# Two more tables looked up in the first two chunks, and the order of work around chunk 1

**Trace summary.** The page is one execution under the profiler, slowest core; times in us unless marked ns, Lnnn a source line. Parts: engine busy times, 40 slices in busy tenths (PEclk is TensorE's granted clock), DMA queues, the critical chain, the costliest instruction groups (busy, mean ns, idle before and its releaser), DMA issues.

```text
span 370.8 us, 14362 instructions
## 1 busy us (share of the span) xinstructions
PE 336.0 (91%) x6276; PEld 312.1 (84%) x6276; DVE 253.0 (68%) x743; ACT 173.2 (47%) x292; POOL 251.6 (68%) x267
## 2 busy tenths in 40 slices
PE   3767559978999999999999999999999999999697
PEld 2766549977889998899889988999889998999685
DVE  5999835887269953898179944997189846981132
ACT  6755232644436553554345552555345442655314
POOL 5777777777777777777777777777777777740020
PEclk9999988998999999999999999999999999999999
DMA  7866632663226522552216522542235422620130
GB/s 206 229 178 173 187 107 54 208 188 90 67 59 211 141 62 69 188 141 79 71 53 225 136 54 68 203 129 80 74 120 167 125 63 59 213 62 4 77 109 0
DMA packets 35066, 43.86 MB, mean 118 GB/s; under 512 B 16934, under 2 KB 27064, under 8 KB 35004
## 3 DMA queue, kind: packets, MB, share of 16 engines
q1 hardware_dynamic: 22636, 25.07, 21.0%
q0 software_dynamic: 8320, 16.92, 17.6%
q10 hardware_dynamic: 4048, 0.97, 1.2%
HBM read 32.39 MB, written 10.53 MB: 116 GB/s over the span
## 4 chain that ended last, share of the span: by engine, by line
PE 76%; POOL 8%; issue 6%; DMA 4%; ACT 2%; SPq 2%; DVE 1%; ACTq 0%
PE Fps L639 32%; PE Gps L662 15%; PE Lps L682 9%; POOL X L353 8%; PE Fps L649 6%; PE Mps L695 4%; PE Lps L677 4%; PE Mps L700 2%; SPq L258 2%; PE Gps L801 1%; DMA Z<-late 1%; PE Mps L708 1%; DMA wraw<-in_w_pairs_dram 1%; DMA wraw<-in_w_dram 1%; DMA X<-in_tbl_dram,idx 1%
## 5 line engine op out<-in xcount | busy, mean ns | idle before, releaser
L353 POOL DMA_INDIRECT X<-in_tbl_dram,idx x256 | 248.4, 970 | 79.7 <-issue 76.5
L524 DVE TENSOR_SCALAR onehot<-lidx,rows 125x256 fp32r<-125x256 f16 x640 | 200.6, 387 | 17.3 <-PE Fps L639 14.9
L639 PE MATMUL Fps<-onehot,tbl 125*128 125x256 f32 x1280 | 177.3, 293 | 11.9 <-ACT XT L380 7.0
L639 PEld LDWEIGHTS Fps<-onehot,tbl 125*128 125x128 f32 x1280 | 162.0, 195 | 17.6 <-ACT XT L380 8.2
L373 ACT ACTIVATE XT<-Fps 128x256 f32<-128x256 f32 x80 | 53.5, 713 | 60.6 <-PE Fps L639 59.7
L662 PE MATMUL Gps<-XT 128*32 128x27 f32 x4096 | 56.5, 197 | 7.5 <-issue 6.0
L662 PEld LDWEIGHTS Gps<-XT 128*32 128x32 f32 x4096 | 46.9, 111 | 18.6 <-issue 8.4
L380 ACT ACTIVATE XT<-Fps 128x512 f32<-128x512 f32 x64 | 47.8, 747 | 5.0 <-PE Fps L649 5.0
L395 ACT ACTIVATE late<-Gps 128x432 f32<-128x432 f32 x32 | 30.4, 949 | 36.0 <-PE Gps L662 35.7
L649 PE MATMUL Fps<-ident,X 128*128 128x128 f32 x256 | 38.9, 274 | 7.4 <-DMA X<-in_tbl_dram,idx 5.6
L555 DVE TENSOR_TENSOR H1R<-late,H1R 128x256 fp32r<-128x256 f32 x32 | 13.7, 428 | 44.3 <-ACT late L407 41.9
(11 more groups left out here) (61 smaller groups left out, 137.2 us busy)
## 6 DMA issues: line engine op xcount, KB each, us to landing
Z<-late SPq DMA_DIRECT2D x8, 864.0 KB
late<-in_lookup_tables_dram SPq DMA_DIRECT2D x10, 448.0 KB
X<-in_tbl_dram,idx POOLq DMA_INDIRECT x256
Z<-late SPq DMA_DIRECT2D x8, 416.0 KB
lidx<-ids_dram SPq DMA_DIRECT2D x7, 384.0 KB, 4.2
lidx<-ids_dram SPq DMA_DIRECT2D x7, 256.0 KB, 3.3
late<-Z SPq DMA_DIRECT2D x60, 29.2 KB
D<-in_dense_dram SPq DMA_DIRECT2D x8, 128.0 KB
```

Of the source, the lines that this page charges most:

```text
L353: pool.indirect_dma_start(X[:, i % XGROUPS, n, :], None, a[f"tbl_{GATHERED[s]}"], bass.IndirectOffsetOnAxis(idx[:, c * TILES + h, s:s + 1], 0)
L524: last = dve.tensor_scalar(onehot[u % ONEHOTS][:, k, :], lidx[0:VP, u, :], rows[:, k:k + 1], None, ALU.is_equal)
L639: last = pe.matmul(Fps[:, fill_bank(fill), 0:CHUNK], tbl[:, u, part, k, :], onehot[u % ONEHOTS][:, k, :], start=(k == 0 and part == 0), st ...
```

**Old kernel.**

- time, median of 3 runs (lowest to highest): 372.2 us (370.37 to 373.75)
- the profiled execution: its time, its span: 372.62 us, 370.8 us
- busy share of the span: PE, DVE, ACT, POOL: 91%, 68%, 47%, 68%
- an indirect gather on POOL (256 of them), then idle ("issue"): 0.97 us, then 0.30 us
- ACT's eviction of a lookup, of a group of four transposes: 0.713 us, 0.747 us
- PE busy in 0-60 us, in 80-90 us, in 150-340 us: 37.93, 6.94, 187.70 us
- granted clock in 50-60 us, in 80-90 us, later: 0.66, 0.83, 1.00

**Computes.**

```python
e = jnp.stack([tbl_0[ids[:, 0]], ..., tbl_25[ids[:, 25]]], axis=1)          # 2048 x 26 x 128, fp32
combined = jnp.concatenate([dense_output[:, None, :], e], axis=1)           # 27 features
interactions = jnp.einsum('bfd,bgd->bfg', combined, combined)
iu, ju = jnp.triu_indices(27, k=1)
z = jnp.concatenate([dense_output, interactions[:, iu, ju]], axis=1)        # 128 + 351
h = jnp.concatenate([z, dense_output], axis=1)                              # 607
h = jnp.maximum(h @ W_top1 + b_top1, 0.0)                                   # 512
h = jnp.maximum(h @ W_top2 + b_top2, 0.0)                                   # 256
y = h @ W_top3
```

**Change tried.**

- `EXTRA`: tables 19 and 21 are looked up in chunks 0 and 1 as well (twelve lookups instead of ten; the halves of their tables lie in `W2` and `H1R`, free until then) and gathered from chunk 2 on. GpSimd issues 28 gathers instead of 32 in each of the first two chunks.
- Chunk 0's one-hot matrices compare with a constant k in place of a column of `rows`; the first row of each partition is subtracted when ScalarE spreads the indices.
- Six lookups of chunk 1 (two before) stand among and behind chunk 0's products; three of them use the PSUM banks of layers 1 and 2. Chunk 1's transposes come later in turn.
- The last third of layer 1's pair weights is loaded ahead of chunk 0's pack; layer 2's weights are split among layer 1 of chunk 0 instead of ahead of it, and TensorE waits for them only at layer 2.
- The matmuls run while the last chunk's products come back (`WARMING`) are 26 instead of 40.

```diff
+EXTRA = [19, 21]
+FIRST_CHUNKS = 2
+UA = U + len(EXTRA)
...
+AHEAD = 2
+AHEAD_IN_1 = 6
+SPARE = {3: "L0", 4: "L1", 5: "M"}
...
+def order(c):
+    if c == 0:
+        return list(range(UA))
+    if c < FIRST_CHUNKS:
+        return [0, 1, 2, 3] + list(range(U, UA)) + list(range(4, U))
+    return list(range(U))
...
+TRANSPOSES = {0: {4: [(0, 0)], 5: [(0, 1)], 6: [(0, 2)], 7: [(0, 3)], 8: [(1, 0)], 9: [(1, 1)], 10: [(1, 2)], 11: [(1, 3)]},
+              1: {6: [(0, 0)], 7: [(0, 1)], 8: [(0, 2)], 9: [(0, 3), (1, 0)], 10: [(1, 1), (1, 2)], 11: [(1, 3)]},
+              2: {2: [(0, 0)], 3: [(0, 1)], 4: [(0, 2)], 5: [(0, 3)], 6: [(1, 0)], 7: [(1, 1)], 8: [(1, 2)], 9: [(1, 3)]}}
+def transposes_after(c, p):
+    return TRANSPOSES[min(c, 2)].get(p, [])
+def group_members(c, t):
+    return [s for s in TGROUPS[t] if c >= FIRST_CHUNKS or GATHERED[s] not in EXTRA]
...
-WARMING = 40
+WARMING = 26
...
+        def table(u):
+            if u < U:
+                return tbl[:, u, :, :, :]
+            place = W2 if u == U else H1R
+            return place[0:VP, :, :, :].rearrange("p a k n -> p a (k n)").rearrange("p a (k d) -> p a k d", d=D)
...
             sp.dma_start(wraw[0:KR, :], a["w1_pairs"][:, 0:2 * N1]).then_inc(wraw_landed[1], 16)
-            pack(0)
             sp.wait_ge(w_lo, 2)
             sp.dma_start(wraw[0:KR, 0:N1], a["w1_pairs"][:, 2 * N1:]).then_inc(wraw_landed[2], 16)
+            pack(0)
...
-                        for n, s in enumerate(TGROUPS[t]):
+                        for n, s in enumerate(group_members(c, t)):
                             pool.indirect_dma_start(
...
-                act.activation(lidx[:, us[0]:us[-1] + 1, :], place.rearrange("p (u b) -> p u b", b=CHUNK), ACT.Copy
-                               ).then_inc(first_lidx_ready, 1)
+                act.activation(lidx[0:VP, us[0]:us[-1] + 1, :], place[0:VP, :].rearrange("p (u b) -> p u b", b=CHUNK),
+                               ACT.Identity, bias=minus_first_row[:, 0:1]).then_inc(first_lidx_ready, 1)
...
-            for r in range(ROUNDS):
-                products_to_sbuf(0, r)
+            products_to_sbuf(0, 0)
+            products_to_sbuf(0, 1)
+            weights_hi(1, W1[:, 0, 0:2, :], wraw[0:KR, :].rearrange("p (k n) -> p k n", k=2))
+            products_to_sbuf(0, 2)
+            products_to_sbuf(0, 3)
...
+                    lookup_out(c, p)
+                    if c == 1 and p == AHEAD_IN_1:
+                        dense_out(c)
+                    for group in transposes_after(c, p):
+                        transpose_out(c, *group)
+                    if p == 4 + (c == 1) * 3:
                         last_k_tile_back(c - 1, (0, 1))
+                    if p == 5 + (c == 1) * 3:
                         last_k_tile_back(c - 1, (2, 3))
...
                 products_to_sbuf(c, 0)
+                if c == 1:
+                    weights_hi(3, W2[:, 0, :, :], wraw[:, :].rearrange("p (k n) -> p k n", k=NB1))
...
-                        last = dve.tensor_scalar(onehot[u % ONEHOTS][:, k, :], lidx[0:VP, u, :], rows[:, k:k + 1], None,
+                        last = dve.tensor_scalar(place[:, k, :], lidx[0:VP, u, :], rows[:, k:k + 1] if c else float(k), None,
                                                  ALU.is_equal)
...
-            for u in range(U):
-                one_hot(0, u)
-                table_lo(u)
+            for p in range(UA):
+                one_hot(0, p)
+                table_lo(p)
+            one_hot(1, 0)
+            one_hot(1, 1)
...
                     layer1_parts(c - 1, n)
+                    if c == 1 and n == 1:
+                        weights_lo(3, W2[:, 1, :, :], wraw[:, :].rearrange("p (k n) -> p k n", k=NB1),
+                                   W2[:, 0, :, :])
...
             def layer2(c, m):
                 cols = slice(m * P, (m + 1) * P)
+                if c == 0 and m == 0:
+                    pe.wait_ge(w_lo, 4)
...
-            for u in range(AHEAD):
-                feature_fills(0, u)
-            for c in range(CHUNKS):
-                for u in range(AHEAD, U):
-                    feature_fills(c, u)
-                if c == 0:
-                    for g in range(6):
-                        products(0, g)
-                    feature_fills(1, 0)
-                    products(0, 6)
-                    feature_fills(1, 1)
-                    products(0, 7)
-                    continue
+            for p in range(UA):
+                feature_fills(0, p)
+            products(0, 0)
+            products(0, 1)
+            for p in range(AHEAD_IN_1 - 1):
+                feature_fills(1, p)
+                products(0, p + 2)
+            products(0, 7)
+            feature_fills(1, AHEAD_IN_1 - 1)
+            for c in range(1, CHUNKS):
+                for p in range(ahead(c), len(order(c))):
+                    feature_fills(c, p)
                 if c == 1:
-                    pe.wait_ge(w_lo, 4)
+                    pe.wait_ge(features_out, PLACE[1, ("lookup", AHEAD_IN_1 - 1)] + 1)
+                    pe.wait_ge(w_lo, 3)
```

More of the change, by code:

```diff
@@ L26 @@
 KH = VK // HALVES
-LIDX_GROUPS = [(0, 6), (6, U)]
+LIDX_GROUPS = [(0, 6), (6, UA)]
 LAST = CHUNKS - 1
 STAGES = 3
-GATHERED = [s for s in range(SPARSE) if s not in LOOKUPS]
+GATHERED = [s for s in range(SPARSE) if s not in LOOKUPS + EXTRA] + EXTRA
 NG = len(GATHERED)
@@ L40, with ahead @@
 SLOTS = [s + 1 for s in LOOKUPS] + [0] + [s + 1 for s in GATHERED]
-TRANSPOSES_AFTER = {2: (0, 0), 3: (0, 1), 4: (0, 2), 5: (0, 3), 6: (1, 0), 7: (1, 1), 8: (1, 2), 9: (1, 3)}
-FILLS = []
[L45 to L55, removed]
+FEATURE_SLOT = list(range(U)) + [DENSE + 1 + GATHERED.index(s) for s in EXTRA]
+AHEAD = 2
+AHEAD_IN_1 = 6
+FBANKS = 3
+SPARE = {3: "L0", 4: "L1", 5: "M"}
+SPREADS = (UA + 1) // 2
+def order(c):
[4 more added lines that the diff above has]
+    return list(range(U))
+def ahead(c):
+    return AHEAD_IN_1 if c == 1 else AHEAD
+TRANSPOSES = {0: {4: [(0, 0)], 5: [(0, 1)], 6: [(0, 2)], 7: [(0, 3)], 8: [(1, 0)], 9: [(1, 1)], 10: [(1, 2)], 11: [(1, 3)]},
[5 more added lines that the diff above has]
+    return [s for s in TGROUPS[t] if c >= FIRST_CHUNKS or GATHERED[s] not in EXTRA]
+FILLS = []
+for _c in range(CHUNKS):
+    _turn = 0
+    for _p in range(len(order(_c))):
+        for _fill in [("lookup", _p)] + transposes_after(_c, _p):
+            if _c == 1 and _fill[0] == "lookup" and _p in SPARE:
+                FILLS.append((_c, _fill, SPARE[_p]))
+            else:
+                FILLS.append((_c, _fill, _turn % FBANKS))
+                _turn += 1
+PLACE = {(c, fill): i for i, (c, fill, bank) in enumerate(FILLS)}
+FILLED_BY = [sum(c <= _c for c, fill, bank in FILLS) for _c in range(CHUNKS)]
+LOOKUPS_BEFORE = [sum(len(order(c)) for c in range(_c)) for _c in range(CHUNKS)]
+assert NG == 4 * NT and not any(n % ONEHOTS for n in LOOKUPS_BEFORE)
 LAST_READS = {"sp": [(0, 0), (0, 1), (1, 0), (2, 0)], "act": [(0, 2), (1, 1), (1, 2), (2, 1)],
               "pool": [(0, 3), (1, 3), (2, 2), (2, 3)]}
-WARMING = 40
+WARMING = 26
 SQ = P // QUAD
@@ L97, in dlrm_tower @@
         idx = sbuf("idx", [P, B // P, NG], i32)
-        ids_dram = nc.dram_tensor("ids_dram", (U, B - CHUNK), fp16, kind="Internal").ap()
-        lidx = sbuf("lidx", [P, U, CHUNK], fp16)
-        ident16 = sbuf("ident16", [U, U], fp16)
+        ids_dram = nc.dram_tensor("ids_dram", (UA, B - CHUNK), fp16, kind="Internal").ap()
+        lidx = sbuf("lidx", [P, UA, CHUNK], fp16)
+        ident16 = sbuf("ident16", [UA, UA], fp16)
         rows32 = sbuf("rows32", [VP, VK], i32)
         rows = sbuf("rows", [VP, VK])
+        minus_first_row32 = sbuf("minus_first_row32", [VP, 1], i32)
+        minus_first_row = sbuf("minus_first_row", [VP, 1])
         ident = sbuf("ident", [P, P])
@@ L198, in dlrm_tower, with looked_up_by @@
         y_stored = sem("y_stored")
-        def looked_up_by(c, u, half):
-            return HALVES * (c * U + u) + half + 1
+        def looked_up_by(c, p, half):
+            return HALVES * (LOOKUPS_BEFORE[c] + p) + half + 1
         def transposed_by(c, h, t):
@@ L207, in group_index, with rows_in_ring, fill_bank @@
             return (c * TILES + h) * NT + t
-        def fill_bank(fill):
-            return FILLS.index(fill) % FBANKS
+        def rows_in_ring(i):
+            return sum(len(group_members(n // (TILES * NT), n % NT)) for n in range(i % XGROUPS, i + 1, XGROUPS))
+        def fill_bank(c, fill):
+            bank = FILLS[PLACE[c, fill]][2]
+            return Mps[:, :] if bank == "M" else Lps[:, int(bank[1]), :] if bank in ("L0", "L1") else Fps[:, bank, :]
         def layer1_bank(c, n):
@@ L225, in group_of, with group_rows @@
             return [g for g, (u0, u1) in enumerate(LIDX_GROUPS) if u0 <= u < u1][0]
+        def group_rows(c, g):
+            u0, u1 = LIDX_GROUPS[g]
+            return u0, min(u1, len(order(c)))
         def indices_in_dram(c, g):
-            u0, u1 = LIDX_GROUPS[g]
```

(109 more changed lines are left out.)

30 lines of the change are left out of this document (16 added, 14 removed).

**Outcome.** New time over old: 0.9863, so faster.

The changed kernel takes 368.0 us (366.3 to 370.14, four runs) against 372.5 us (370.37 to 373.75) for the kernel before: a ratio of 0.9863, with a 95% interval of 0.9815 to 0.9912 (the quotient of the two medians is 0.988). Medians are of all runs of a kernel; ratios and intervals are of its fast runs alone, those within 1.5% of its fastest.

The account below looks back on a forecast made before the run. From chunk 2 on TensorE sets the time; what counts is when chunk 1's first products start, and the tail. From 372.2 us, 3.2 us for the earlier start and 1.7 us at the end give 367.3 us, range 362.5 to 371.5 us.

Parts of the forecast that it names:

- Eight gathers fewer bring the rows 10 us earlier, and the waits for them go: GpSimd before chunk 1's products: eight gathers fewer at 1.27 us bring its rows 10 us earlier, ending TensorE's waits for gathers.
- The constant takes some 0.04 us off each of the 96 compares, and products start at 48.5 us: VectorE's one-hots in chunk 0: constant operand saves 3.8 us over 96 compares, so chunk 0's products start at about 48.5 us.
- The 5.3 us that it gave for two more tables: VectorE in chunk 0: two more tables cost 7.5 us at the old pace, starting products 5.3 us later than 47.21.
- Lookups among the products fill the gaps; about 67 us to the last eviction: TensorE in chunk 0's products: six lookups instead of two fill three idle gaps, with the last eviction at about 67 us.
- ScalarE's evictions set chunk 1's products, at about 86.5 us: ScalarE after chunk 0's products: evictions and some 5 us of other work put chunk 1's products at 86.5 us, 3 us earlier.
- Layer 2's split moves off the path: Weight split before chunk 1's products: layer 2's split no longer lies on the path; no size given.
- 14 warming matmuls fewer give 1.7 us: Kernel's end: 14 of 40 warming matmuls go; first pairs ready at 357.7 us, matmuls lasted until 359.6, about 1.7 us gained.
- The other side: the constant saves nothing and the gaps stay, 374 us: Chunk 0: without both savings, its 5.3 us and the fuller ScalarE outweigh the rest, 374 us; chance of slower 0.07.

**Why the prediction was nearly right, and which of its steps missed.**

The forecast was 367.3 us, 3.2 us from an earlier start of chunk 1's products and 1.7 us from the end. Measured were 368.0 us, and in the profiled execution 3.93 us and 1.64 us. The main cause of the gain is that TensorE no longer idles between the start of chunk 0's products and that of chunk 1's: 7.06 us of idle time, at a mean granted clock of 0.80 and 0.93 in the two stages, became 0.43 us at 1.00, and 42.48 us became 36.42, with two lookups more to do. Four parts of the change are each needed for the gain. With the extra tables left out the changed kernel took 374.85 us, with two lookups among chunk 0's products instead of six 376.13 us, with layer 2's split back ahead of layer 1 375.53 us, with the column compared again 372.4 us (there the two stages stay as short, but chunk 0's products start 4.1 us later). So undoing any one of them gives the whole gain of 4.5 us back, or nearly, which fits waits that lie just behind one another; with the split back (ratio 1.007) or two lookups (1.009) the kernel is slower than before, without the extra tables (0.9998 to 1.0081) that is not certain.

Point by point:

- *Eight gathers fewer bring the rows 10 us earlier, and the waits for them go.* The direction held, the size missed: TensorE's waits for gathers fell from 5.6 to 3.6 us in all. Chunk 0's last gather was issued only 0.56 us earlier than before (42.46 against 43.02 us), chunk 1's last 6.44 us earlier (77.81 against 84.25). The rest went because GpSimd is slower beside the compares with a constant: a gather was issued every 1.43 us instead of 1.25 while they ran, and every 1.25 us again in the changed kernel with the column back, where the same two gathers came 5.36 and 11.34 us earlier than before. The constant put alone into the kernel before made it slower, 377.43 us, with the 64th gather 4.4 us later. So one wait of 3.60 us stayed, now near the end of chunk 0, for a gather that also took long to land. The Trainium skill's page "SBUF — State Buffer", section "Who interferes with whom", says that a VectorE operation in a two-port mode and a GpSimd instruction hold each other off. The traces agree in that a gather took 0.94 us beside compares with a column and 1.02 to 1.24 us beside those with a constant; which mode a compare ran in they do not record.
- *The constant takes some 0.04 us off each of the 96 compares, and products start at 48.5 us.* The term was sized too small: 0.10 us each (1.81 us in place of 2.63 for eight), so that VectorE was through with twelve tables at 41.34 us, where with the column back it took until 50.14 us. The products still started at 49.34 us, for the gather and a lookup at a low clock behind it (3.19 us, granted clock 0.60 from 45 to 48 us). The step took VectorE to be all that sets chunk 0's end. That the start came within 0.8 us of the forecast is luck: of some 9 us that VectorE gained, 4.1 us reached the products (53.47 us with the column back), near the 3.8 us of the forecast. The 5.3 us that it gave for two more tables, with no working from their 7.5 us on VectorE, were 6.3 us. The Trainium skill's page "VectorE: DVE Perf Modes", section "The TRN2 errata — SBUF-src ops pay a fixed extra latency per instruction", gives 58 cycles at 0.96 GHz plus the elements divided by the speed of the mode. For 256 elements that makes an estimate of 0.33 us at single and 0.19 us at double rate. A compare in a run of eight took 0.329 us with a column, which agrees with the first, and 0.226 us with a constant, 0.03 us above the second.
- *Lookups among the products fill the gaps; about 67 us to the last eviction.* Right: that eviction began at 67.11 us. With two lookups among them the products' stage took as long as with six, 18.54 against 18.73 us, with the idle time back.
- *ScalarE's evictions set chunk 1's products, at about 86.5 us.* The time came out near, 85.76 us, the reason was wrong: ScalarE, given 19.5 us of work, was busy for 12.15 of the 17.69 us ahead of it, TensorE for 17.53 us, so TensorE's own work set that point. This too is luck.
- *Layer 2's split moves off the path.* Right, though it was given no price: put back, it cost 7.5 us (375.53 against 368.0 us), 4.83 us of idle TensorE and then matmuls at a low clock.
- *14 warming matmuls fewer give 1.7 us.* In the profiled executions before and after it fits, 1.64 us. But with 40 again the changed kernel took 369.4 us, a ratio that differs by 0.0012 and is not resolved, and its end took 0.9 us longer. In all eight traces the first pairs are ready 7.8 to 7.9 us after the issue that sends the products out. With 40 the matmuls end 9.0 to 9.8 us after it, with 26 they end after 6.3 to 7.9 us, and TensorE then idled up to 1.55 us. So the pairs limit the gain, and its size hangs on when the matmuls start.
- *The other side: the constant saves nothing and the gaps stay, 374 us.* The first half alone, with the column back, gave 372.4 us; the second half alone, two lookups ahead, gave 376.13 us. The way existed, and its price was too low; the two halves together were not run.

That the total came within 0.7 us is in part luck: the misses had opposite signs, gathers slower than assumed and compares faster, and ScalarE's evictions, too long in the sum, stood in for TensorE's own work.

**What to carry to other kernels.**

Where several engines take turns as the limit of a stage, ask for each part what the next wait behind it is: here more gathers, a late lookup order or an early weight split each cost the whole gain or more, though the other parts stood. A faster instruction on one engine is to be priced with what it does to its neighbour: 0.10 us off a compare cost a gather beside it 0.1 to 0.3 us; alone it made the kernel before slower (377.43 us), among the other parts it was worth 4.4 us (368.0 against 372.4 us). Idle TensorE cost twice here, the gap and then the lower clock behind it (3.79 us for a lookup of 2.15). Lookups that were ready cost no time between many small matmuls (18.73 us with six, 18.54 with two).

**What the runs showed of the hardware.**

- A compare of 125x256 fp16 into fp32r with a constant took 0.226 us in runs of eight, with a column as the operand 0.329 us, in chunk 0 of the changed kernel and of the same kernel with the column back.
- Beside compares with a constant, indirect gathers on GpSimd took 1.02 and 1.24 us by turns, beside compares with a column 0.94 us.
- Products of 128x27 without larger matmuls between them left TensorE idle for 1.49 and 2.89 us at a time with nothing in the timeline that it waited for; 16 matmuls of a lookup behind took 3.79 us instead of 2.15, at a granted clock of 0.50, the 1.2 GHz level. In all eight traces such idle stretches (32 of over 0.4 us after 40 us) ended 1.2 to 1.6 us after a 16 KB load of instructions had landed. That TensorE waited for its instructions is what this points to; no run varied it.
- In the changed kernel the gather that TensorE waited for near the end of chunk 0, the 26th of 28, landed about 4.7 us after its issue (39.60 us, with TensorE's transposes at 44.30), where the last of chunk 0 in the kernel before took 2.74 us. The loads of chunk 1's indices run at that time, with the DMA engines' share at 1.01 from 39 to 42 us. That they are the reason was not tried.
